# Local-attention block on one core: output projection in three reduced-precision passes, first layer's weight preparation moved into the stage before, and the first sequence's squares placed ahead of the decay tables

## The chip, the cores and the metric

The kernel runs on one core of one Trainium2 chip. The metric is the device time of one execution in microseconds; for a changed kernel it is compared with the kernel before on the same chip.

## The reference

The input is 8 sequences of 512 tokens with 128 features. The computation, cut to what matters here:

```python
xn = layernorm(x)
x  = x + retention(xn) + transformer(xn)     # stage 1 and stage 2 here
xn = layernorm(x)
x  = x + softmax_attention(xn) + mlp(xn)     # stages 3 and 4

def transformer(x):                          # DEPTH = 6 layers, 16 heads of 64, INNER = 1024
    for i in range(6):
        x = attn_layer(shift_tokens(x), Wqkv[i], q_scale[i], k_scale[i], Wo[i]) + x
        x = ffn_layer(shift_tokens(x), ...) + x

def attn_layer(x, Wqkv, qs, ksc, Wo):
    q, k, v = split(x @ Wqkv)                # 128 -> 3 * 1024
    q, k = l2norm(q) * qs, l2norm(k) * ksc   # then rotary with a scale
    out = local_attention(q, k, v)           # windows of 32 that look back one window
    return out @ Wo                          # 1024 -> 128: the output projection

def retention(x):                            # 16 heads, S = gamma * S + v k, gamma = sigmoid(log_gamma)
    ...                                      # needs powers of gamma: the decay tables
```

## The kernel before

Features lie on the 128 partitions, tokens along the free dimension; `xa` holds the stream of all 4096 tokens. Four stages follow one another, each an own block with a barrier at its end: `retention_stage`, `transformer_stage`, the softmax attention and the MLP. In each stage every engine has a program written out by hand: a loop over periods, in which each engine does its share of several sequences or tiles at different distances, and semaphores between them.

**Retention.** Each sequence takes four periods u. Two sequences ahead of the main work, `mean`, `center`, `square_x`, `variance`, `inverse_deviation`, `correction` (VectorE) and `normalize` (GpSimd) make the layer norm. ScalarE's program begins with the decay work, and only behind it enters the loop: it waits for VectorE's preparation of `gam`, takes Exp and Ln of it, and makes the decay tables (16 activations on L655 and three more). VectorE's program begins with a wait for all 12 constant loads. The order list in front of the loops hands out two PSUM banks in turn.

**Transformer.** A tile is 128 tokens; there are 6 layers x 8 sequences x 4 tiles = 192, and the loop variable t has one period for each. In period t TensorE computes the scores of tile t (L1476), projects q and k of tile t+2 and v of tile t+1 (`passes`, L1434), turns several things, weighs values (`weigh`, L1519), and in every second period runs `output(h)` for a pair of tiles (96 times). Every fourth period has the hidden layer of one sequence (`hidden`, L1567), the one after it `mlp_output` (L1574), then `final` on VectorE (L1721). The two banks `PT` are handed out in the order list `turns`; a matmul that takes a bank first waits, in `emptied`, until the item two places before it was read out.

The projections of q, k and v are exact to about fp32 in three passes over halves: ScalarE copies the operand to a `F32R` tensor (`high_weights`, `high_x`; the high half), GpSimd subtracts to get the low half (`low_weights`, `low_x`), and `passes` adds high x high, low x high and high x low in one bank. The output projection instead is a plain fp32 matmul:

```python
for a in range(PAIRS):          # 8
    last = nc.tensor.matmul(bank(("wo", h))[:, 0:2 * TILE], wo[:, a, :], ot[:, a, :],
                            start=(a == 0), stop=(a == PAIRS - 1))
```

Its operand `ot` is written by ScalarE in `copy_result` from the banks ("on", n, f). All loads of a layer's weights go through SyncE's queue; those of layer 0 are issued at the stage's start (`load_raw(0)`, ..., `load_wo(0)`, `load_mlp(0)`), ahead of the first load of x (`shifted_x`), and `high_weights`/`low_weights` of layer 0 run in periods -3 and -2.

Of the kernel before, what the change touches and what calls it, by code (L numbers as in the profile page):

```python
# [19 lines left out]
SEQS = 8  # L20
# [83 lines left out]
def retention_stage(nc, ps, sem, w, xn, xr, kept, ones, eps, ident):  # L104
# [6 lines left out]

    with ExitStack() as c:
# [56 lines left out]
        neg_ready = sem("ret_neg_ready")  # L169
        exp_ready = sem("ret_exp_ready")  # L170
        gamma_ready = sem("ret_gamma_ready")
        ln_ready = sem("ret_ln_ready")
        power_done = sem("ret_power_done")
# [89 lines left out]
        with nc.Block() as block:  # L263

            @block.sync
            def _(sp):
# [19 lines left out]
            def _(pool):  # L286
# [41 lines left out]
                for u in range(-2 * PASSES, TOTAL + 3):  # L328
# [11 lines left out]
                    if p == 2 and is_seq(b - 1):  # L340
                        residual(b - 1)

# [121 lines left out]
            def _(dve):  # L464
# [73 lines left out]
                nc.vector.tensor_scalar(gam[:, :], gam[:, :], -80.0, None, ALU.max).then_inc(neg_ready, 1)  # L538
# [9 lines left out]
                nc.vector.tensor_scalar(gam[:, :], gam[:, :], 2.0 ** -64, None, ALU.max).then_inc(gamma_ready, 1)  # L548
                nc.vector.memset(vz[:, :, :, :], 0.0).then_inc(vz_zeroed, 1)
                dve.wait_ge(power_done, 1)  # L550
# [6 lines left out]
                for u in range(-2 * PASSES, TOTAL + 2):  # L557
# [11 lines left out]
                    if p == 2 and is_seq(b + 2):  # L569
                        correction(b + 2)  # L570
# [4 lines left out]
            def _(act):  # L575
# [76 lines left out]
                nc.scalar.activation(lng[:, :], gam[:, :], ACT.Ln).then_inc(ln_ready, 1)  # L652
                act.wait_ge(ln_ready, 1)
# [4 lines left out]
                nc.scalar.activation(kdec[:, :], lng[:, 0:HEADS], ACT.Exp, scale=left[:, 0:1]).then_inc(power_done, 1)  # L658
                for u in range(-2 * PASSES, TOTAL + 2):
# [10 lines left out]
                    if p == 0 and is_seq(b + 2):  # L670
                        square_x(b + 2)
# [6 lines left out]
                    if p == 2 and is_seq(b + 2):  # L678
# [381 lines left out]
def transformer_stage(nc, ps, sem, w, xa, ones, eps, ident):  # L1060
# [6 lines left out]
    with ExitStack() as c:  # L1067
# [6 lines left out]
        whi = sb("whi", [128, 3 * INNER], F32R)  # L1074
        wlo = sb("wlo", [128, 3 * INNER], F32R)
        wraw = sb("wraw", [128, 3 * INNER])
        wo = sb("wo", [128, PAIRS, 128])
# [11 lines left out]
        pick = sb("pick", [32, 2, CH], F32R)  # L1089
# [22 lines left out]
        ot = sb("ot", [128, PAIRS, 2 * TILE])  # L1112
        xf = sb("xf", [128, L])
        xc = sb("xc", [128, L])
        xsq = sb("xsq", [128, L])
        rst = sb("rst", [128, L])
        cor = sb("cor", [128, L])
# [5 lines left out]
        wraw_loaded = sem("tr_wraw_loaded")  # L1123
# [3 lines left out]
        whi_ready = [sem(f"tr_whi_ready_{i}") for i in "qkv"]  # L1127
        wlo_ready = [sem(f"tr_wlo_ready_{i}") for i in "qkv"]
# [28 lines left out]
        on_ready = sem("tr_on_ready")  # L1157
        ot_ready = sem("tr_ot_ready")
        xb_ready = sem("tr_xb_ready")
# [101 lines left out]
        with nc.Block() as block:  # L1261

            @block.sync
            def _(sp):
                def load_raw(l):
                    if l:
                        for i in range(3):
                            sp.wait_ge(wlo_ready[i], l)
# [8 lines left out]
                def load_wo(l):  # L1277
                    if l:
                        sp.wait_ge(xb_ready, 2 * SEQS * l)
                    sp.dma_start(wo[:, :, :].rearrange("p a b -> p (a b)"),  # L1280
# [44 lines left out]
                load_raw(0)  # L1325
# [1045 lines left out]
```

## Time and profile before

| what | value |
|---|---|
| median of 3 runs | 4518.24 us (4501.77 to 4518.69) |
| the profiled execution | 4515.73 us |
| its span (first to last instruction) | 4513.5 us |
| mean granted TensorE clock in the span | 0.959 of 2.4 GHz |
| TensorE matmul busy | 4049.5 us, 90% of the span |
| VectorE, ScalarE, GpSimd busy | 2952.2, 2690.6, 2415.2 us |

Busy time is the union of an engine's instructions. A matmul's duration in the trace includes its way through the array, so consecutive matmuls overlap; what a stream of them costs is read from their starts. An fp32 matmul stands in the trace as two records, one with `F32R` operands as one.

### The profile page before, as it was taken

Reading aid. Unit: us, or ns where it says so; the run is one execution under the profiler, and the core shown is the slowest. Engines: PE = TensorE matmul, PEld = TensorE weight load, DVE = VectorE, ACT = ScalarE, POOL = GpSimd, SP = SyncE. Lnnn points to the kernel's source line nnn. Section 1 sums busy time; section 2 is a strip of 40 time slices with the busy share of each in tenths; the row PEclk is TensorE's granted clock in tenths of the full one; section 3 lists DMA queues with packets and bytes.
Section 4 is the critical chain, followed back from the end, with each engine's and each line's share of the span. In section 5 each row is a group of like instructions: output and inputs, shape, how many; then the busy total and the mean of one; then the engine's idle time right before and its main releaser. Section 6 shows DMA issues by size and latency. Waiting matters only on the chain. (4 is left out here: it accounts for less than half of the span.)

```text
span 4513.5 us, 159955 instructions
## 1 busy us (share of the span) xinstructions
PE 4049.5 (90%) x69386; PEld 2706.1 (60%) x69386; DVE 2952.2 (65%) x4406; ACT 2690.6 (60%) x4867; POOL 2415.2 (54%) x2162
## 2 busy tenths in 40 slices
PE   6789999999999999999999999999999995588887
PEld 4556676666666666766666666666666662122223
DVE  4566666767666666666666666666666764477755
ACT  5455666666666666666666656666656663266665
POOL 3375656656566666566665656666666650211105
PEclk9989999999999999999999999999999997599978
DMA  0123222332222322223222232222232221211100
GB/s 27 54 59 82 61 69 60 77 81 66 64 63 69 87 70 62 70 58 97 64 63 64 63 88 66 71 63 67 65 79 60 68 62 31 42 26 25 28 11 23
DMA packets 163965, 271.59 MB, mean 60 GB/s; under 512 B 40228, under 2 KB 49444, under 8 KB 162244
## 3 DMA queue, kind: packets, MB, share of 16 engines
q1 hardware_dynamic: 163272, 261.39, 23.2%
q8 instruction: 552, 9.04, 0.9%
q14 instruction: 141, 1.16, 0.1%
HBM read 23.96 MB, written 4.19 MB: 6 GB/s over the span
## 5 line engine op out<-in xcount | busy, mean ns | idle before, releaser
L1377 POOL TENSOR_TENSOR tr_qm<-tr_qm,tr_qn 128x1024 f32<-128x1024 f32 x384 | 907.1, 2373 | 324.6 <-DVE tr_qn L1654 324.3
L1767 ACT ACTIVATE tr_sqr<-ps 128x512 f32<-128x512 f32 x768 | 457.3, 596 | 653.6 <-PE ps L1434 620.3
L1371 POOL TENSOR_TENSOR tr_qm<-tr_qm,tr_rn 128x1024 f32<-128x1024 f32 x384 | 723.8, 1906 | 15.1
L1434 PE MATMUL ps<-tr_whi,tr_xhi 128*128 128x512 f32 x1152 | 561.0, 487 | 34.4 <-POOL tr_wlo L1392 23.1
L1651 DVE TENSOR_TENSOR tr_qm<-ps,tr_rope 128x512 f32<-128x512 f32 x768 | 526.6, 686 | 74.8 <-ACT tr_sqr L1767 55.3
L1654 DVE TENSOR_TENSOR tr_qn<-ps,tr_rope 128x512 f32<-128x512 f32 x768 | 521.9, 680 | 0.0
L1536 PE MATMUL ps<-ident,tr_qm 128*128 128x128 f32 x3072 | 431.5, 281 | 55.8 <-ACT tr_pt L1793 47.5
L1662 DVE TENSOR_REDUCE tr_ss<-tr_sqr 128x16 f32<-128x1024 f32 x384 | 463.5, 1207 | 0.0
L1671 DVE TENSOR_REDUCE tr_nmx<-ps 128x8 f32<-128x512 f32 x384 | 247.3, 686 | 328.3 <-PE ps L1476 328.3
L1793 ACT ACTIVATE tr_pt<-ps 128x512 f32<-128x512 f32 x384 | 209.1, 595 | 421.5 <-PE ps L1503 421.5
L1434 PE MATMUL ps<-tr_wlo,tr_xhi 128*128 128x512 f32 x1152 | 458.7, 398 | 0.9 <-issue 0.9
L1434 PE MATMUL ps<-tr_whi,tr_xlo 128*128 128x512 f32 x1152 | 458.7, 398 | 0.0
L977 DVE TENSOR_REDUCE sm_nmax<-ps 128x1 f32<-128x512 f32 x512 | 320.4, 682 | 176.4 <-PE ps L901 176.4
L1536 PEld LDWEIGHTS ps<-ident,tr_qm 128*128 128x128 f32 x3072 | 340.0, 141 | 156.4 <-ACT tr_pt L1793 94.6
L1034 ACT ACTIVATE sm_pt<-ps 128x512 f32<-128x512 f32 x512 | 276.0, 600 | 173.4 <-PE ps L912 173.1
L1546 PE MATMUL ps<-tr_ot,tr_wo 128*128 128x256 f32 x1536 | 347.3, 379 | 0.0
L1476 PEld LDWEIGHTS ps<-tr_kt,tr_qt 64*32 64x32 f32 x24576 | 274.9, 105 | 119.4 <-issue 115.9
L1476 PE MATMUL ps<-tr_kt,tr_qt 64*32 64x64 f32 x24576 | 315.0, 225 | 29.9 <-issue 29.7
L1546 PEld LDWEIGHTS ps<-tr_ot,tr_wo 128*128 128x128 f32 x1536 | 291.9, 190 | 62.4 <-issue 12.0
L1519 PEld LDWEIGHTS ps<-tr_v,tr_pt 64*32 64x32 f32 x24576 | 259.0, 105 | 109.2 <-issue 108.7
L1434 PEld LDWEIGHTS ps<-tr_whi,tr_xhi 128*128 128x128 f32 x1152 | 218.2, 189 | 166.9 <-issue 125.1
L1567 PE MATMUL ps<-tr_xc,tr_w 128*128 128x512 f32 (+1 forms) x576 | 280.6, 610 | 38.9 <-ACT tr_kt L1811 28.6
(235 smaller groups left out, 7352.3 us busy)
## 6 DMA issues: line engine op xcount, KB each, us to landing
tr_v<-tr_tv SPq DMA_DIRECT2D x1152, 128.0 KB
tr_v<-tr_tv SPq DMA_DIRECT2D x672, 64.0 KB
tr_wraw<-in_tr_wqkv SPq DMA_DIRECT2D x6, 1536.0 KB
tr_xs<-xa SPq DMA_DIRECT2D x48, 128.0 KB, 2.4
tr_xf<-xa SPq DMA_DIRECT2D x48, 128.0 KB, 2.3
tr_xs<-xa SPq DMA_DIRECT2D x48, 127.8 KB, 3.0
tr_xf<-xa SPq DMA_DIRECT2D x48, 127.8 KB, 2.3
sm_qs<-sm_hi SPq DMA_DIRECT2D x64, 64.0 KB
```

The lines of the kernel that those rows point to most:

```text
L977: nc.vector.tensor_reduce(nmax[:, q % 2, r * TPS + i:r * TPS + i + 1], PM[n % RING], AX.X, ALU.max, negate=True).then_inc(max_done, 1)
L1371: nc.gpsimd.tensor_tensor(x, x, rn[:, n % 2, i, :].unsqueeze(2).broadcast_to([128, HEADS, DH]), ALU.mult).then_inc(scaled, 1)
L1377: nc.gpsimd.tensor_tensor(x, x, qn[:, 2 * i:2 * i + 2, :], ALU.add).then_inc(add_done, 1)
L1434: last = nc.tensor.matmul(out, x[:, par, tokens], wt[:, col:col + CH], start=(k == 0), stop=(k == 2))
L1476: last = nc.tensor.matmul(PS[e][wi * WIN:(wi + 1) * WIN, hp * 2 * WIN:(hp + 1) * 2 * WIN], qt[r, hp, wi * WIN:(wi + 1) * WIN], kt[r, hp, t ...
L1536: last = nc.tensor.transpose(bank(("qk", n, i))[:, a * 128:(a + 1) * 128], qm[:, n % 2, i, a * 128:(a + 1) * 128], ident[:, :])
L1546: last = nc.tensor.matmul(bank(("wo", h))[:, 0:2 * TILE], wo[:, a, :], ot[:, a, :], start=(a == 0), stop=(a == PAIRS - 1))
L1567: nc.tensor.matmul(bank((kind, j, i))[0:HW[i], :], w1[:, at:at + HW[i]], xc[:, :], start=True, stop=True).then_inc(turn_done, 1)
L1651: nc.vector.tensor_tensor(heads(qm[:, n % 2, i, :]), heads(PK[i % 2]), cos.unsqueeze(1).broadcast_to([128, 8, DH]), ALU.mult)
L1654: nc.vector.tensor_tensor(qn[:, i, :].rearrange("p (h a d) -> p h a d", a=2, d=DH // 2), swapped, sin.rearrange("p (a d) -> p a d", a=2).u ...
L1662: nc.vector.tensor_reduce(ss[:, n % 2, i, :], sqr[:, 2 * i:2 * i + 2, :].rearrange("p a (h d) -> p (a h) d", d=DH), AX.X, ALU.add).then_in ...
L1767: nc.scalar.activation(sqr[:, i, :], PK[i % 2], ACT.Square).then_inc(sq_done, 1)
```

## The change

Three parts.

1. **Output projection over halves.** `copy_result` (ScalarE) now writes the high half `othi` (`F32R`); a new VectorE step `low_result(n, f)` (two for each tile, behind `rotate(t + 2, 1)`) subtracts it from the same bank into `otlo`. Bank and matmul now wait for this step (`ot_ready`). `output(h)` issues 24 matmuls with `F32R` operands where 8 in fp32 stood. The weights `wo` are loaded into the freed `wraw` in the first period of a layer, and split there by `high_wo` (ScalarE) and `low_wo` (GpSimd) in the third.
2. **First layer's q, k, v weights.** `wraw`, `whi`, `wlo` live outside of both stages. Their load is issued in the retention behind the loads of x; the three copies and three subtractions run in the fourth period of some of the retention's sequences. In the transformer the loads of `wraw` and `wo` no longer stand in front of the first x, and `low_weights`, `high_weights` begin with layer 1. `xsq` shares its storage with `rst`, and the constant `pick` shrinks to 32 x 2 x 8, read with a broadcast.
3. **Order at the retention's start.** VectorE clears `vz` and does `center(0)` before it waits for the constants; ScalarE loads one table that has Ln and Exp, does `square_x(0)` first, then the Exp of `gam`, `inverse_deviation(0)`, and then the decay tables. VectorE's `correction(0)` comes before its wait for them.

```diff
@@ retention, SyncE and GpSimd
                 for b in range(1, SEQS):
                     load_x(b)
+                sp.dma_start(wraw[:, :], w["tr_wqkv"][0:128, :]).then_inc(wraw_loaded, 16)
...
+                    if p == 3 and b in (4, 5, 6):
+                        i = (1, 0, 2)[b - 4]
+                        cols = slice(i * INNER, (i + 1) * INNER)
+                        pool.wait_ge(whi_ready[i], 1)
+                        nc.gpsimd.tensor_tensor(wlo[:, cols], wraw[:, cols], whi[:, cols].bitcast(FP32),
+                                                ALU.subtract).then_inc(wlo_ready[i], 1)
@@ retention, VectorE
+                nc.vector.memset(vz[:, :, :, :], 0.0).then_inc(vz_zeroed, 1)
+                center(0)
                 dve.wait_ge(loaded, LOADS)
...
-                center(0)
-                dve.wait_ge(exp_ready, 1)
+                dve.wait_ge(exps_done, 1)
...
-                nc.vector.memset(vz[:, :, :, :], 0.0).then_inc(vz_zeroed, 1)
-                dve.wait_ge(power_done, 1)
+                correction(0)
+                dve.wait_ge(exps_done, 3)
@@ retention, ScalarE
-                act.wait_ge(neg_ready, 1)
-                nc.scalar.activation(gam[:, :], gam[:, :], ACT.Exp).then_inc(exp_ready, 1)
-                act.wait_ge(gamma_ready, 1)
+                nc.scalar.preload_act_table_set("natural_log_exp_and_others")
+                square_x(0)
+                act.wait_ge(gam_ready, 1)
+                nc.scalar.activation(gam[:, :], gam[:, :], ACT.Exp).then_inc(exps_done, 1)
+                inverse_deviation(0)
+                act.wait_ge(gam_ready, 2)
...
+                    if p == 3 and b in (2, 3, 4):
+                        i = (1, 0, 2)[b - 2]
+                        act.wait_ge(wraw_loaded, 16)
+                        nc.scalar.activation(whi[:, i * INNER:(i + 1) * INNER], wraw[:, i * INNER:(i + 1) * INNER],
+                                             ACT.Copy).then_inc(whi_ready[i], 1)
@@ transformer, SyncE
-                load_raw(0)
                 load_scales(0)
...
-                load_wo(0)
                 load_mlp(0)
...
-                    if 0 < l < DEPTH and rest == 2:
+                    if 0 <= l < DEPTH and rest == 0:
                         load_wo(l)
@@ transformer, TensorE
                     for a in range(PAIRS):
-                        last = nc.tensor.matmul(bank(("wo", h))[:, 0:2 * TILE], wo[:, a, :], ot[:, a, :],
-                                                start=(a == 0), stop=(a == PAIRS - 1))
+                        for k, (wt, o) in enumerate(((wohi, othi), (wohi, otlo), (wolo, othi))):
+                            last = nc.tensor.matmul(bank(("wo", h))[:, 0:2 * TILE], wt[:, a, :], o[:, a, :],
+                                                    start=(a == 0 and k == 0), stop=(a == PAIRS - 1 and k == 2))
@@ transformer, VectorE
+                def low_result(n, f):
+                    dve.wait_ge(othi_ready, 2 * n + f + 1)
+                    o = (slice(None), slice(4 * f, 4 * f + 4), slice(n % 2 * TILE, (n % 2 + 1) * TILE))
+                    nc.vector.tensor_tensor(otlo[o], bank(("on", n, f)).rearrange("p (i t) -> p i t", t=TILE),
+                                            othi[o].bitcast(FP32), ALU.subtract).then_inc(ot_ready, 1)
...
                         rotate(t + 2, 1)
+                    if is_tile(t - 2):
+                        low_result(t - 2, 0)
+                        low_result(t - 2, 1)
+                    if is_tile(t + 2):
                         sum_squares(t + 2, 0)
@@ transformer, ScalarE (GpSimd has low_wo at the same place)
+                def high_wo(l):
+                    act.wait_ge(wo_loaded, 16 * (l + 1))
+                    if l:
+                        act.wait_ge(xb_ready, 2 * SEQS * l)
+                    nc.scalar.activation(wohi[:, :, :], woraw, ACT.Copy).then_inc(wohi_ready, 1)
...
+                    if 0 <= l < DEPTH and rest == 2:
+                        high_wo(l)
                     l, rest = divmod(t + 3, SEQS * TPS)
-                    if 0 <= l < DEPTH and rest == 0:
+                    if 0 < l < DEPTH and rest == 0:
                         high_weights(l, 1)
```

## Rows read from the trace of the kernel before

**Rows 1.** The page, busy time by engine.
```profile
PE 4049.5 (90%) x69386; PEld 2706.1 (60%) x69386; DVE 2952.2 (65%) x4406; ACT 2690.6 (60%) x4867; POOL 2415.2 (54%) x2162
```

**Rows 2.** Stretches: start:end, length, busy time by engine, PEclk, DMA share, GB/s.
```profile
210.00:220.00 10.00, 0.00 (x0) 0.00 (x0) 0.26 (x3) 0.00 (x0) 1.20 (x2) 0.50 0.82 286
...
253.80:3700.00 3446.20, 3274.46 (x61285) 2339.42 (x61286) 2354.07 (x3429) 2137.49 (x3885) 2142.54 (x1956) 1.00 0.27 70
...
1009.90:1083.10 73.20, 69.74 (x1299) 49.87 (x1298) 49.77 (x72) 45.04 (x82) 44.48 (x42) 1.00 0.27 66
```

**Rows 3.** Waits, whole span: waiting, waited for; us in total, times, longest.
```profile
DVE xa L1695 <- PE ps L1546: 270.3, 96, 4.3
```

**Rows 4.** Timeline of PE matmuls around one output projection: start, us, instruction.
```profile
1006.46 3.62 PE L1546 MATMUL ps<-tr_ot,tr_wo 128*128 128x256 f32 x16
1009.91 0.59 PE L1469 MATMUL ps<-tr_mask,tr_identb 128*128 128x512 bf16 x2
...
1012.26 0.40 PE L1434 MATMUL ps<-tr_whi,tr_xlo 128*128 128x512 f32 x1
...
1013.20 0.39 PE L1434 MATMUL ps<-tr_wlo,tr_xhi 128*128 128x512 f32 x1
```

**Rows 5.** Timeline of PE in the retention: matmuls of 64 columns.
```profile
190.07 1.77 PE L387 MATMUL ps<-ret_qd,ret_held 128*128 128x64 f32 x14
```

**Rows 6.** Timeline of PE at half clock, the transformer's first projections.
```profile
230.79 0.63 PE L1434 MATMUL ps<-tr_wlo,tr_xhi 128*128 128x512 f32 x1
231.21 0.63 PE L1434 MATMUL ps<-tr_whi,tr_xhi 128*128 128x512 f32 x1
```

**Rows 7.** Timeline of DVE, then PE, in a period with mlp_output.
```profile
1069.81 1.21 DVE L1662 TENSOR_REDUCE tr_ss<-tr_sqr 128x16 f32<-128x1024 f32 x1
1071.16 0.69 DVE L1651 TENSOR_TENSOR tr_qm<-ps,tr_rope 128x512 f32<-128x512 f32 x1
...
1073.79 0.75 DVE L1721 SCALAR_TENSOR_TENSOR xa<-ps,tr_b,xa 128x512 f32<-128x512 f32 x1
1075.20 1.29 DVE L1687 TENSOR_TENSOR tr_on<-ps,tr_rr 128x512 f32<-128x512 f32 x2 [0.66 <-PE ps L1519]
```
```profile
1075.10 1.09 PE L1503 MATMUL ps<-ident,tr_pw 128*128 128x128 f32 x8
```

**Rows 8.** Timeline of the first 28 us; in brackets the idle time before, and its releaser.
```profile
4.18 2.07 PE L395 MATMUL ps<-xr,ones 128*128 128x512 f32 x2 [4.18 <-DMA xr<-in_x]
...
9.97 0.18 DVE L538 TENSOR_SCALAR ret_gam<-ret_gam 128x17 f32<-128x17 f32 x1
...
13.63 3.92 ACT L655 ACTIVATE ret_decay<-ret_lag,ret_lng 128x64 f32<-128x64 f32 x16
...
18.08 0.61 ACT L599 ACTIVATE ret_xsq<-xa 128x512 f32<-128x512 f32 x1
...
20.86 0.69 ACT L605 ACTIVATE ret_rst<-ps,eps 128x512 f32<-128x512 f32 x1 [0.86 <-PE ps L400]
21.58 0.63 ACT L607 ACTIVATE ret_rst<-ret_rst 128x512 f32<-128x512 f32 x1
...
27.98 3.75 PE L409 MATMUL ps<-ret_wkv,xa 128*128 128x256 f32 x8 [7.16 <-POOL xa L322]
```

**Rows 9.** Timeline of the transformer's start.
```profile
217.74 0.56 SPq L1297 DMA_DIRECT2D tr_xs<-xa  x1
...
225.38 0.63 ACT L1826 ACTIVATE tr_xhi<-tr_xs 128x512 fp32r<-128x512 f32 x1 [1.54 <-DMA tr_xs<-xa]
...
229.80 0.76 PE L1434 MATMUL ps<-tr_whi,tr_xhi 128*128 128x512 f32 x1 [23.10 <-POOL tr_wlo L1392]
...
242.81 2.36 POOL L1392 TENSOR_TENSOR tr_wlo<-tr_wraw,tr_whi 128x1024 fp32r<-128x1024 f32 x1 [1.55 <-ACT tr_whi L1836]
...
248.37 1.97 PE L1536 MATMUL ps<-ident,tr_qm 128*128 128x128 f32 x8 [0.86 <-POOL tr_qm L1371]
```

**Rows 10.** Timeline of POOL in a middle sequence of the retention.
```profile
140.81 1.27 POOL L291 TENSOR_TENSOR ret_qd<-ret_q,ret_qdec 128x512 f32<-128x512 f32 x1 [8.42 <-ACT ret_q L621]
```

More of the change, by code:

```diff
@@ L100, in _, with retention_stage @@
                                          bias=eps[:, 0:1]).then_inc(std_done, 1)
-def retention_stage(nc, ps, sem, w, xn, xr, kept, ones, eps, ident):
+def retention_stage(nc, ps, sem, w, xn, xr, kept, ones, eps, ident, first):
+    wraw, whi, wlo, wraw_loaded, whi_ready, wlo_ready = first
     with ExitStack() as c:
@@ L568, in _ @@
                         sum_squares(b + 1)
-                    if p == 2 and is_seq(b + 2):
+                    if p == 2 and 0 < b + 2 < SEQS:
                         correction(b + 2)
@@ L657, in _ @@
                 nc.scalar.activation(over[:, :], ahead[:, HALF - 1:HALF], ACT.Exp, scale=lng[:, HEADS:HEADS + 1])
-                nc.scalar.activation(kdec[:, :], lng[:, 0:HEADS], ACT.Exp, scale=left[:, 0:1]).then_inc(power_done, 1)
+                nc.scalar.activation(kdec[:, :], lng[:, 0:HEADS], ACT.Exp, scale=left[:, 0:1]).then_inc(exps_done, 1)
                 for u in range(-2 * PASSES, TOTAL + 2):
@@ L669, in _ @@
                         square(b + 1)
-                    if p == 0 and is_seq(b + 2):
+                    if p == 0 and 0 < b + 2 < SEQS:
                         square_x(b + 2)
@@ L677, in _ @@
                         deviation(b + 1)
-                    if p == 2 and is_seq(b + 2):
+                    if p == 2 and 0 < b + 2 < SEQS:
                         nc.scalar.preload_act_table_set("natural_log_exp_and_others")
@@ L1057, in _, with transformer_stage @@
                             exponential(u, i)
-def transformer_stage(nc, ps, sem, w, xa, ones, eps, ident):
+def transformer_stage(nc, ps, sem, w, xa, ones, eps, ident, first):
     with ExitStack() as c:
@@ L1073, in transformer_stage @@
         FIRST_PERIOD, PERIODS = -5, NT + 6
[L1074 to L1077, printed above, removed]
+        wraw, whi, wlo, wraw_loaded, whi_ready, wlo_ready = first
+        woraw = wraw[:, 0:INNER].rearrange("p (a b) -> p a b", b=128)
+        wohi = sb("wohi", [128, PAIRS, 128], F32R)
+        wolo = sb("wolo", [128, PAIRS, 128], F32R)
         w1 = sb("w1", [128, 2 * HID])
@@ L1088, in transformer_stage @@
         mask = sb("mask", [128, 2, CH], BF16)
-        pick = sb("pick", [32, 2, CH], F32R)
+        pick = sb("pick", [32, 2, PAIRS], F32R)
         xs = sb("xs", [128, L])
@@ L1266, in load_raw @@
                     if l:
-                        for i in range(3):
-                            sp.wait_ge(wlo_ready[i], l)
+                        sp.wait_ge(wolo_ready, l)
                     sp.dma_start(wraw[:, :], w["tr_wqkv"][l * 128:(l + 1) * 128, :]).then_inc(wraw_loaded, 16)
@@ L1277, in load_wo @@
                 def load_wo(l):
-                    if l:
-                        sp.wait_ge(xb_ready, 2 * SEQS * l)
-                    sp.dma_start(wo[:, :, :].rearrange("p a b -> p (a b)"),
+                    for i in range(3):
+                        sp.wait_ge(wlo_ready[i], l + 1)
+                    sp.dma_start(wraw[:, 0:INNER],
                                  w["tr_wo"][l * 128:(l + 1) * 128, :]).then_inc(wo_loaded, 16)
@@ L1420, in _ @@
                         low_x((t + 4) // TPS)
+                    l, rest = divmod(t, SEQS * TPS)
+                    if 0 <= l < DEPTH and rest == 2:
+                        low_wo(l)
                     l, rest = divmod(t + 3, SEQS * TPS)
-                    if 0 <= l < DEPTH and rest == 0:
+                    if 0 < l < DEPTH and rest == 0:
                         low_weights(l, 1)
                         low_weights(l, 0)
-                    if 0 <= l < DEPTH and rest == 1:
+                    if 0 < l < DEPTH and rest == 1:
                         low_weights(l, 2)
@@ L1493, in shift @@
                     for e in range(2):
-                        last = nc.tensor.matmul(PS[e], mt[:, :], pick[:, e, :], start=False, stop=True,
+                        last = nc.tensor.matmul(PS[e], mt[:, :],
+                                                pick[:, e, :].unsqueeze(2).broadcast_to([32, PAIRS, 2 * WIN]), start=False, stop=True,
                                                 skip_group_check=True)
@@ L2215, in plain @@
             return lambda i: buf[:, bass.ds(i * L, L)]
+        weights = ctx.enter_context(ExitStack())
+        wraw = weights.enter_context(nc.sbuf_tensor("tr_wraw", [128, 3 * INNER], FP32))
+        whi = weights.enter_context(nc.sbuf_tensor("tr_whi", [128, 3 * INNER], F32R))
+        wlo = weights.enter_context(nc.sbuf_tensor("tr_wlo", [128, 3 * INNER], F32R))
+        first = (wraw, whi, wlo, sem("tr_wraw_loaded"), [sem(f"tr_whi_ready_{i}") for i in "qkv"],
+                 [sem(f"tr_wlo_ready_{i}") for i in "qkv"])
         with ExitStack() as part:
@@ L2226, in _ @@
                     nc.vector.memset(eps[:, :], LN_EPS)
-            retention_stage(nc, ps, sem, w, plain(xa), plain(xr), kept, ones, eps, ident)
-        transformer_stage(nc, ps, sem, w, xa, ones, eps, ident)
+            retention_stage(nc, ps, sem, w, plain(xa), plain(xr), kept, ones, eps, ident, first)
+        transformer_stage(nc, ps, sem, w, xa, ones, eps, ident, first)
+        weights.close()
         with ExitStack() as part:
```

53 lines of the change are left out of this document (30 added, 23 removed).

## The prediction

> **What bounds the kernel now.** I read the busy times first: TensorE is busy for 90% of the span, the next engine for 65% [rows 1]. An average over four stages says little, so the stretches came next [rows 2]: from 253.8 to 3700 us the transformer runs, at full clock, with TensorE busy 3274 of 3446 us and no other engine over 2354. That stretch is three quarters of the time, and every change to the output projection is worth what it is worth there. One cycle of four periods (a sequence) takes 73.2 us, with 69.7 of TensorE, 49.8 of VectorE, 45.0 of ScalarE and 44.5 of GpSimd. The waits say the same from the other side: all 96 residual additions on VectorE wait for the output projection, 2.8 us each on average [rows 3]. So in this stage time that TensorE no longer needs comes off the span, as long as nothing else becomes late. The other two places are the ones in which TensorE stands still: the first 28 us [rows 8] and the transformer's start, where it does nothing at all from 210 to 220 us while the loads move 286 GB/s [rows 2], and begins at 229.80 [rows 9].
>
> **The output projection.** Removed are 8 fp32 matmuls of 256 columns. They start at 1006.46, the next line starts at 1009.91 [rows 4]: 3.45 us, or 0.216 for each of 16 records. Added are 24 matmuls of 256 columns with F32R operands. No row shows that form, so it is bounded. From above the nearest is L1434, the same operands with 512 columns: from 1012.26 to 1013.20 there are four gaps, 0.235 each, for 512 columns [rows 4]. If all of that goes by the column, 256 columns take 0.1175. If it is the time of 512 columns at 2.4 GHz (0.213) and a fixed rest of 0.022, 256 take 0.107 + 0.022 = 0.129. From below, the weight load: the 14 records of L387 carry only 64 columns each with full 128x128 weights, and take (1.77 - 0.28) / 13 = 0.115 each including a longer first gap, 0.112 without it [rows 5]; that is a weight load, and 24 matmuls have 24 of them. At half clock the same F32R form takes 0.42 to 0.43 [rows 6], which is 512 columns at 1.2 GHz (0.427) with no rest at all; a fixed rest would have shown there, so I lean to the lower values and take 0.122. As a pessimistic end I let weight load and stream interfere by more than they do at 512 columns, 0.14, twice the 0.022 and some more.
>
> At 0.122 one projection takes 24 x 0.122 = 2.93 us, so 0.52 less, and 96 of them save 50 us. Ends: 0.112 saves (3.45 - 2.69) x 96 = 73 us, 0.14 saves (3.45 - 3.36) x 96 = 9 us.
>
> The Trainium skill's page "TensorE: Matmul & The Clock Gate" (Part 2, Back-to-back issue gap) gives N/2.4 + 2.5 ns for a warm matmul, and P/1.2 ns for a weight load beside it. By that rule 512 columns would take 216 ns and 256 columns 109; the rows show 235 ns for 512 [rows 4], so the rule does not hold for this form as it stands. By it the projection would take 2.6 us, a saving of about 80 us; the sum does not use it.
>
> **What it adds elsewhere.** VectorE gets two subtractions a tile, each 128x512 with one operand in PSUM. The like instruction L1687 stands at 1.29 us for two [rows 7], 1.2 of it occupied: 4.8 us in a cycle where VectorE has 49.8 of 73.2. They stand behind `rotate(t+2, 1)`, so project 2 and 3, which wait for rotates 0 and 1, are not touched. Queued behind them are the sum of squares, rotates 2 and 3, `final`, the normalization of `on` and the sum of weights. The tightest wait is in the period with `mlp_output`: `final` must have read its bank before the second half of the turns on L1503 may write it. Now `final` ends at 1074.54; the turns start at 1075.10, eight of them in 1.09 us [rows 7], so the fifth comes at about 1075.54: a slack of 1.0. The subtractions shift VectorE by 1.2 less its gaps of 0.14 at 1071.02 and 0.14 at 1073.65 [rows 7], so 0.92: nothing is lost, at worst 0.3 us x 48 = 14 us if the shift is 1.3. I book 2 us. The banks of "on" come free about 1.5 us later, and are wanted at 1071.0 at the earliest by `mlp_output`, where the first subtraction would end near 1070.5. The copies on ScalarE keep their size. Per layer, `high_wo` (1.0) and `low_wo` (2.4 as L1392 [rows 9]) come in once in eight cycles, on engines with over 25 us of room in each; the load of `wo` goes behind a wait that is over by then. Nothing. Should any of them not be covered, it is 6 x 2.4 = 14 us at most.
>
> **The retention's start.** Now `square_x(0)` waits behind the decay tables and starts at 18.08, TensorE's first rows at 27.98 [rows 8]. After: the mean is done at 6.25, `center(0)` ends at 7.0 (the clearing of `vz`, 3.7 us, fits before it), the squares at 7.6, the variance 2.1 later at 9.7. ScalarE then waits for the constants: `gam` is ready at 10.15, its Exp ends at 10.4, and Ln and Exp of the variance (0.69 + 0.63) end at 11.8, where now they end at 22.2. Everything from there to TensorE's rows hangs on it, so the gain is 10.4 us. The decay tables (3.92 and 0.7) end near 16.7, before TensorE's rows at 17.6 lead to anything that wants them. Ends: 6, if the constants or the one table load are 4 us later than I read them, and 11.
>
> The six new steps in the retention cost about 1 us on ScalarE (whose copies of like size stand before the subtraction of [rows 9]) and 2.4 on GpSimd a sequence; GpSimd idles 8.4 at that place [rows 10]. Nothing; uncovered it would be 3 x 2.4 = 7 us.
>
> **The transformer's start.** The first x is loaded at 217.74 and used at 225.38, since the queue has 1.5 MB of `wraw` and 0.5 MB of `wo` ahead of it; TensorE begins at 229.80 [rows 9]. Without the two the issue comes 0.85 earlier, and about 1.8 MB are left, which at the 286 GB/s of that stretch [rows 2] are over by 217.5: x lands about 3 us behind its issue, near 220.5. High half 0.63, low half 1.27, so TensorE begins near 222.5: 7.2 us. Further on, the v weights' copy no longer holds up ScalarE's squares, nor its subtraction (2.36 at 242.81) GpSimd's scaling, for which TensorE waits at 248.37 [rows 9]: 1.9 us. Together 9, ends 6 and 12.
>
> **Sum.** 50 - 2 + 10.4 + 9 = 67 us. 4515.7 - 67 = 4449, the profiled execution being 2.5 below the median; I forecast 4450.
>
> **The rivals.**
>
> *A. The weight load is not hidden at 256 columns (ends slower).* At 512 columns the next load has 0.213 us of stream to hide behind; at 256 columns only 0.107, less than the 0.112 that it takes [rows 5]. If load and stream then follow one another, a matmul takes 0.112 + 0.107 = 0.219, one projection 5.26 us, 1.8 more than now: 96 x 1.8 = 174 us more, less 19 from the starts, about 4670. It turns the change into a loss from 0.152 us a matmul on, (3.45 + 19.4/96) / 24. For it: the forms with 512 columns cannot show it. Against it: L1546 itself hides each load behind 0.213, and the retention's 64 columns show load and short stream at 0.112 together, not 0.112 + 0.053. Chance 0.08.
>
> *B. VectorE or a bank becomes late.* The 1.2 us a tile appear in the cycle, because what follows in VectorE's queue is wanted. If half of it appears, 192 x 0.6 = 115 us more, which ends near 4565; a tenth of it, 23 us, near 4473. For it: five steps stand behind the new ones. Against: the idle of 23 us a cycle on VectorE, and the slacks above. Chance 0.12, mostly in its mild form.
>
> *C. Only the starts count.* The projection takes as long as before (0.14 and over), 4490 to 4497. Chance 0.08.
>
> *D. The weight load and the columns alone set the pace.* 0.112 a matmul, the saving 73 us, near 4426; it is what the page's rule above comes close to. Chance 0.17.
>
> *Mine*, 0.117 to 0.130 a matmul and both starts, 4436 to 4468: 0.55.
>
> **How the numbers follow.** The range reaches from D's value, with the larger starts, 4421, to the pessimistic matmul, 4488, and leaves out A, the strong form of B and the end of C. Within 0.5% of 4518 means within 22.6 us, about what can be told from no change: faster than 4495.6 are mine, D, most of B and C, 0.87; the same 0.05; slower 0.08, of which A is nearly all.
>
> **What would show it.** In the profile after: 24 records of the output line in about 3 us, a start-to-start time of 0.12; the cycle at 72.2 instead of 73.2; the fifth turn on L1503's place not later than its fourth plus 0.11; TensorE's first rows near 17.6; and 5.6 us from the issue of the first x to the first projection, which are 12.1 now. The forecast is wrong if that matmul takes 0.14 or more, or if TensorE now waits for VectorE in each period.

## The result and the profile after

The changed kernel takes 4453.4 us (median of 4 runs, 4452.28 to 4460.75) where the kernel before takes 4518.5 (4 runs, 4501.77 to 4521.07): a ratio of 0.987, with an interval of 0.984 to 0.989. That is 65 us less. The profiled execution took 4453.36 us with a span of 4451.3, so 62.2 us less than the span before. The forecast was 4450.

Busy time by engine, from the page of the changed kernel [rows 1]:

```profile
PE 3982.7 (89%) x69962; PEld 2703.1 (61%) x70154; DVE 3161.9 (71%) x4790; ACT 2691.3 (60%) x4870; POOL 2434.7 (55%) x2168
```

VectorE gained 210 us of busy time, and still the span follows TensorE, whose busy time fell by 67. That fall reads too large: 192 matmul records are missing after (the two counts of the line differ), all of them of the mask's line, which has 384 weight loads and 192 matmuls; so the saving is read from starts, below.

Stretches of the changed kernel, in the columns of [rows 2]: the gap between the stages, the transformer, and two neighbouring cycles of four periods:

```profile
205.00:215.00 10.00, 0.00 (x0) 0.00 (x0) 1.83 (x9) 2.13 (x3) 2.35 (x3) 0.50 0.55 170
236.80:3640.00 3403.20, 3208.72 (x61842) 2333.93 (x62030) 2552.39 (x3806) 2142.43 (x3891) 2161.61 (x1962) 1.00 0.28 71
```
```profile
980.90:1051.10 70.20, 67.69 (x1311) 49.27 (x1314) 53.79 (x80) 45.13 (x82) 44.63 (x42) 1.00 0.27 68
1051.10:1124.20 73.10, 68.25 (x1311) 49.60 (x1314) 53.79 (x80) 44.98 (x82) 44.66 (x42) 1.00 0.27 65
```

TensorE still fills the stage. Two neighbouring cycles differ by 2.9 us, so one cycle shows nothing of a saving of 1 us; over all 188 stretches of four periods, from score to score, the median went from 72.87 to 71.86. VectorE has 53.8 us a cycle where it had 49.8.

The output projection of the changed kernel, TensorE's timeline [rows 4]:

```profile
1048.07 0.28 PE L1569 MATMUL ps<-tr_othi,tr_wohi 128*128 128x256 f32 x1
1048.19 0.28 PE L1569 MATMUL ps<-tr_otlo,tr_wohi 128*128 128x256 f32 x1
1048.31 0.28 PE L1569 MATMUL ps<-tr_othi,tr_wolo 128*128 128x256 f32 x1
...
1050.83 0.28 PE L1569 MATMUL ps<-tr_othi,tr_wolo 128*128 128x256 f32 x1
1051.18 0.38 PE L1490 MATMUL ps<-tr_mask,tr_identb 128*128 128x512 bf16 x1
```

The 24 records stand 0.120 apart: 23 gaps from 1048.07 to 1050.83. Over all 96 projections the median gap is 0.120. The mean is 0.1196 if the first gap of 48 projections is left out: there the first record stands 0.03 behind the last one of the fp32 matmul ahead of it and the next record 0.52 behind that, and the two gaps together are what the two records take in turn (0.43 and 0.12). So a projection takes 24 x 0.1196 = 2.87 us where it took 3.45. The wait that belongs to it [rows 3] fell as well:

```profile
DVE xa L1724 <- PE ps L1569: 211.6, 96, 3.7
```

VectorE in a period with `mlp_output`, and TensorE's turns behind it [rows 7]:

```profile
1042.92 0.74 DVE L1750 SCALAR_TENSOR_TENSOR xa<-ps,tr_b,xa 128x512 f32<-128x512 f32 x1
1043.47 1.09 PE L1525 MATMUL ps<-ident,tr_pw 128*128 128x128 f32 x8
1043.58 1.29 DVE L1710 TENSOR_TENSOR tr_on<-ps,tr_rr 128x512 f32<-128x512 f32 x2
```

`final` (L1750 here, L1721 in [rows 7]) now ends after the turns have begun. From its end to the start of the fifth turn, the one that needs it, it is 1.05 us before and 0.28 to 0.31 after, in all of the 46 periods that have turns behind `final` (the last two have none). The fifth turn comes 0.11 after the fourth, on its place.

The first 18 us of the changed kernel [rows 8]:

```profile
6.48 0.69 DVE L533 TENSOR_TENSOR xa<-xr,ps 128x512 f32<-128x512 f32 x1 [0.40 <-PE ps L401]
7.20 0.63 ACT L606 ACTIVATE ret_xsq<-xa 128x512 f32<-128x512 f32 x1 [4.50 <-DVE xa L533]
7.88 2.08 PE L406 MATMUL ps<-ret_xsq,ones 128*128 128x512 f32 x2 [1.52 <-ACT ret_xsq L606]
10.38 0.22 ACT L659 ACTIVATE ret_gam<-ret_gam 128x17 f32<-128x17 f32 x1 [2.56 <-DVE ret_gam L546]
10.51 0.67 ACT L612 ACTIVATE ret_rst<-ps,eps 128x512 f32<-128x512 f32 x1
11.21 0.63 ACT L614 ACTIVATE ret_rst<-ret_rst 128x512 f32<-128x512 f32 x1
11.98 3.93 ACT L665 ACTIVATE ret_decay<-ret_lag,ret_lng 128x64 f32<-128x64 f32 x16
17.52 1.62 PE L415 MATMUL ps<-ret_wkv,xa 128*128 128x256 f32 x3 [7.56 <-POOL xa L322]
```

The squares come 10.9 us sooner, and TensorE's rows start at 17.52, 10.46 us sooner.

The transformer's start [rows 9]:

```profile
204.94 0.33 SPq L1289 DMA_DIRECT2D tr_qks<-in_tr_qks  x1
...
210.06 0.55 SPq L1312 DMA_DIRECT2D tr_xs<-xa  x1
...
213.09 0.63 ACT L1859 ACTIVATE tr_xhi<-tr_xs 128x512 fp32r<-128x512 f32 x1 [0.72 <-DMA tr_xs<-xa]
213.80 1.26 POOL L1399 TENSOR_TENSOR tr_xlo<-tr_xs,tr_xhi 128x512 fp32r<-128x512 f32 x1 [7.65 <-ACT tr_xhi L1859]
...
215.16 0.76 PE L1455 MATMUL ps<-tr_whi,tr_xhi 128*128 128x512 f32 x1 [14.62 <-POOL tr_xlo L1399]
```

x is used 3.0 us after its issue, where that took 7.6 [rows 9], and from the issue to the first projection it is 5.1 us instead of 12.1. But this stage begins only about 6.2 us sooner, not 10.46. The missing part lies at the retention's end, where TensorE runs a stretch at half clock. The retention's last sequence, in the order of time:

```profile
174.19 4.11 DVE L512 TENSOR_TENSOR ret_vz<-ret_kv,ret_krs 128x128 f32<-128x128 f32 x4
175.55 2.40 POOL L346 TENSOR_TENSOR tr_wlo<-tr_wraw,tr_whi 128x1024 fp32r<-128x1024 f32 x1
...
178.23 2.47 DVE L484 TENSOR_TENSOR ret_at<-ps,ret_decay 128x512 f32<-128x512 f32 x4
179.56 1.71 PE L381 MATMUL ps<-ret_at,ret_vz 64*32 64x64 f32 x64 [1.36 <-DVE ret_at L484]
...
181.20 3.25 PE L393 MATMUL ps<-ret_qd,ret_held 128*128 128x64 f32 x14
```

The 14 matmuls of 64 columns (L393; L387 in [rows 5]) take 3.25 us where they took 1.77: half clock, granted from 179.9 to 190.1. Before, no such stretch stood in the last sequence. The last output projection of the retention starts at 199.44 against 205.60 before, 6.16 us sooner.

Where the 62.2 us of the span came from, read from both traces. A score's start is read here and below at the matmul of the mask just in front of it; of its two records the first is missing in some traces, which makes 0.2 us:

| stretch | before | after | saved |
|---|---|---|---|
| to TensorE's first rows | 27.98 | 17.52 | 10.5 |
| from there to the retention's last output projection | 177.6 | 181.9 | -4.3 |
| from there to the transformer's first score | 48.2 | 37.3 | 10.9 |
| first score to last score | 3469.8 | 3426.1 | 43.8 |
| last score to the end | 789.8 | 788.5 | 1.3 |

### The profile page after: what moved, and what is told of

It reads as the page before. It is cut to its first block and busy times, and to the rows that moved or that the text cites. A ratio compares the mean times of both kernels' runs of the same rounds, so it can differ in the third digit from the quotient of the medians.

```text
span 4451.3 us, 161745 instructions
## 1 busy us (share of the span) xinstructions
PE 3982.7 (89%) x69962; PEld 2703.1 (61%) x70154; DVE 3161.9 (71%) x4790; ACT 2691.3 (60%) x4870; POOL 2434.7 (55%) x2168
## 5 line engine op out<-in xcount | busy, mean ns | idle before, releaser
L1455 PE MATMUL ps<-tr_whi,tr_xhi 128*128 128x512 f32 x1152 | 559.9, 486 | 27.6 <-POOL tr_xlo L1399 14.6
L1541 PE MATMUL ps<-tr_v,tr_pt 64*32 64x64 f32 x24576 | 296.3, 227 | 22.1 <-issue 22.1
L1806 ACT ACTIVATE tr_tv<-ps 128x512 f32<-128x512 f32 x384 | 229.6, 598 | 72.1 <-PE ps L1455 57.6
```

Source lines behind the costliest of these rows:

```text
L1455: last = nc.tensor.matmul(out, x[:, par, tokens], wt[:, col:col + CH], start=(k == 0), stop=(k == 2))
L1541: last = nc.tensor.matmul(PV[f][wi * WIN:(wi + 1) * WIN, cols], pt[r, e, i, wi * WIN:(wi + 1) * WIN], v2[r, n % 2, wi, cols], start=True, ...
```

## The experiments

### One part at a time

Three kernels have one part of the change each. The smaller `pick` and the shared `xsq`, described under part 2, are in both the first and the second of them.

```diff
@@ p1_output: wohi, wolo, othi, otlo, low_result, high_wo, low_wo, 24 matmuls; in the rest the order and the loads of before
+                        for k, (wt, o) in enumerate(((wohi, othi), (wohi, otlo), (wolo, othi))):
@@ p2_weights: early load of wraw, copies and subtractions in the retention; load_wo(0) in the third period
+                sp.dma_start(wraw[:, :], w["tr_wqkv"][0:128, :]).then_inc(wraw_loaded, 16)
@@ p3_order: the retention's start alone
+                center(0)
                 dve.wait_ge(loaded, LOADS)
```

> Part 1 alone: the output projection in three passes over halves; the first layer's weights and the order at the start stay as before. My theory: TensorE's own time is what counts. In the trace after, a projection costs 2.88 us instead of 3.45, so 96 of them save 55 us; I expect 40 to 55 less than before, and no change ahead of the first score. Rival, irregular losses: after the change the transformer's regular periods are 55 us shorter in sum, but only 44 arrive; if the loss of 11 belongs to part 1 (VectorE's longer queue at each layer's start, and TensorE's clock falling there), this kernel shows it too, with some 44 less than before and half-clock windows at the layers' starts; if it belongs to the shifted start, this kernel saves the full 55. Rival, VectorE: if the new subtractions were wanted in time, the saving would be under 30.

> Part 2 alone: the first layer's q, k and v weights are loaded and split during the retention; output projection and order as before (the smaller pick and the shared xsq are in). My theory: the gain is the time from the transformer's first load to its first score, 42.7 us before and 31.8 in the changed kernel. wo is again loaded at the third period, behind nothing. I expect 11 us less there and 9 to 13 less in all, of which up to 3 from the second matmul of each shift (0.320 instead of 0.335 us). Rival, GpSimd or ScalarE late in the retention: the retention gets longer by up to 7 us, and the total gain is 4 to 6. Rival, chance of the clock: the retention loses 5 us at its end as in the changed kernel if the half-clock window there comes from this part.

> Part 3 alone: the first sequence's squares ahead of the decay work. My theory: TensorE's first rows start at 17.5 us instead of 28.0, and everything behind moves up by 10.5; total 10 less. Rival, the clock: in the changed kernel the last sequence of the retention ran 10 us at half clock (179.9 to 190.1) and gave 4.9 us back; if that comes from the shift of the start against the chip's clock windows, it shows here too, and the total is 5 to 6 less. If it does not show here, it belongs to part 2 or to chance.

| kernel | time, us | ratio to before (interval) | first score | first to last score |
|---|---|---|---|---|
| before | 4518.5 | | 253.8 | 3469.8 |
| p1_output | 4467.3 | 0.989 (0.986 to 0.992) | 256.1 | 3416.1 |
| p2_weights | 4503.0 | 0.997 (0.995 to 0.998) | 247.5 | 3463.5 |
| p3_order | 4504.5 | 0.997 (0.995 to 0.998) | 244.1 | 3470.9 |
| all three | 4453.4 | 0.987 (0.984 to 0.989) | 236.7 | 3426.1 |

The times are medians, the last two columns are read from one profiled execution each. The kernel before, run again beside these kernels and those further down, had medians of 4519.9 and 4517.5, so times of different rows can be compared.

The output projection alone takes 53.7 us off the transformer, near the forecast of 50 less its cost of 2. With it alone the first score comes 2.3 us later than before, where no change was expected. Part 2 gives 10.3 us from the transformer's first load to its first score, where 11 were expected, but the retention gives 4.0 back, and 6.3 are left. Part 3 gives 9.7 up to the first score. The parts do not add up: their spans save 55.4, 14.3 and 16.0 us, 85.7 in all, and together 62.2. Some 15 us of the difference lie between first and last score, 11.5 behind the last score, where no part changes anything. Up to 3 us of it may be the `pick` that is in two of the kernels (the second expectation above). And these are single executions: the times of part 1 alone spread from 4455.9 to 4476.5, those of part 3 from 4490.1 to 4517.6. By the medians the parts save 80.7 us and all three 65.1, and the interval of part 1 alone is 14 us to either side. So it is not shown that the parts lose by being put together.

Part 2 alone brings the stretch at half clock at the retention's end with it: it stands at 190.5 there, 10.2 us long. Part 1 and part 3 alone have none at that place; but part 1 has one from 201.0, inside the last sequence, and part 3 has 17.1 us from 153.5, in the sixth of the eight sequences, which takes 26.3 us there instead of 19.5. Its first sequence took 6.8 us less than before, so the two nearly cancel. In part 2 alone, VectorE, GpSimd and the stretch:

```profile
184.76 4.12 DVE L515 TENSOR_TENSOR ret_vz<-ret_kv,ret_krs 128x128 f32<-128x128 f32 x4
...
186.13 2.39 POOL L349 TENSOR_TENSOR tr_wlo<-tr_wraw,tr_whi 128x1024 fp32r<-128x1024 f32 x1
```
```profile
190.50:200.70 10.20, 10.20 (x200) 8.12 (x192) 4.30 (x11) 0.66 (x2) 2.09 (x1) 0.50 0.02 3
```

### Is VectorE's cost covered, and by how much?

```diff
                     dve.wait_ge(othi_ready, 2 * n + f + 1)
+                    nc.vector.tensor_reduce(spare[:, n % 2, f, :], bank(("on", n, f)).rearrange("p (h j) -> p h j", j=64),
+                                            AX.X, ALU.max)
```

> The changed kernel with one more VectorE instruction of 128x512 from the same PSUM bank ahead of each of the two subtractions into otlo (its result goes nowhere). It doubles what the change costs VectorE (about 1.2 us more a tile) and delays the release of the bank by as much. Theory of the prediction (the 1.2 us a tile were covered, and the tightest cover is `final`, which now ends 0.29 us ahead of the fifth turn on the line of the mask's turns, in every one of the 48 periods; before the change 1.05): the second 1.2 us are not covered there, so TensorE stands about 0.9 us in each of 48 periods and nowhere else as much, 43 us in all, near 4497. Rival B (VectorE is late already in the changed kernel, in all periods): the whole second cost appears in every tile, 192 x 1.2 = 230 us, near 4680; half of it, near 4570. Rival that VectorE never matters: 0 to 5 us, near 4456.

It took 4494.4 us (4492.7 to 4497.17), 41 us more than the changed kernel; between first and last score it is 41.4 us more. The period with `mlp_output`, TensorE and VectorE:

```profile
1052.24 0.65 PE L1526 MATMUL ps<-ident,tr_pw 128*128 128x128 f32 x4
1052.62 0.74 DVE L1753 SCALAR_TENSOR_TENSOR xa<-ps,tr_b,xa 128x512 f32<-128x512 f32 x1
...
1053.42 0.66 PE L1526 MATMUL ps<-ident,tr_pw 128*128 128x128 f32 x4 [0.53 <-DVE xa L1753]
```
```profile
PE ps L1526 <- DVE xa L1753: 24.2, 46, 0.5
```

The eight turns are now four and four. The fifth starts 0.80 after the fourth, where the changed kernel has 0.11: 0.69 us lost, 32 us over the 46 periods. In the changed kernel that wait does not exist. The other 9 to 10 us were not traced to a place. So the first 1.2 us a tile were covered, the slack that was left was 0.29 us, and the place named in the prediction is the one where cover ends first. Had nothing been covered, the second 1.2 us would have cost 230 us.

### Is there a floor under a matmul?

```diff
-                    for a in range(PAIRS):
+                    for e in range(2):
+                        cols = slice(e * TILE, (e + 1) * TILE)
+                        for a in range(PAIRS):
...
-                            last = nc.tensor.matmul(bank(("wo", h))[:, 0:2 * TILE], wt[:, a, :], o[:, a, :],
+                                last = nc.tensor.matmul(bank(("wo", h))[:, cols], wt[:, a, :], o[:, a, cols],
```

> The changed kernel with the output projection in 48 F32R matmuls of 128 columns where it has 24 of 256: the same columns, twice the weight loads. If the weight load sets a floor of 0.112 us a matmul, as the retention's 64-column matmuls show it, one projection takes 48 x 0.112 = 5.4 us, 2.5 more, and 96 of them 240 us: near 4690; the records of the line are then 0.112 apart. If the stream alone sets the pace (0.12 a 256 columns, 0.06 a 128), the projection stays at 2.9 us and the time at 4453. If load and stream follow one another (rival A), a record takes 0.112 + 0.053 = 0.165, one projection 7.9 us, and the time is near 4930.

It took 4678.9 us (4670.11 to 4683.86), a ratio of 1.035 (1.033 to 1.037) to the kernel before. The records of the line:

```profile
1096.52 0.28 PE L1571 MATMUL ps<-tr_otlo,tr_wohi 128*128 128x128 f32 x1
1096.64 0.27 PE L1571 MATMUL ps<-tr_othi,tr_wolo 128*128 128x128 f32 x1
...
1101.66 0.27 PE L1571 MATMUL ps<-tr_othi,tr_wolo 128*128 128x128 f32 x1
```

46 gaps from 1096.52 to 1101.66 are 0.112 each, where 128 columns alone would be 0.053. That is the 0.112 of L387 [rows 5] again, with twice its columns: the pace does not follow the columns streamed any more, and both forms load 128 columns of weights. That the weight load is this floor is inferred from it; load and stream, at any rate, do not follow one another, which would take 0.165. It is no floor for every matmul: the retention's 64 small matmuls with 32 columns of weights (L375 of the kernel before) take 1.10 us together. First to last score is 3654.8 us, 228.7 more than after, 2.38 for each projection: 48 x 0.1115 - 2.87 is 2.5.

### Periods in which TensorE waits for the rope tables

The saving of 56 us by the matmuls' own starts, (3.45 - 2.87) x 96, came to 43.8 between first and last score. In the changed kernel's transformer nine stretches of 3.4 us run at half clock, five before. Five of the nine begin in the period in which the rope tables of the layers 1 to 5 are made (a sixth in that period of the last layer, which makes none). The start of one of the five, GpSimd, VectorE and TensorE, and the stretch itself:

```profile
1917.97 2.39 POOL L1405 TENSOR_TENSOR tr_wlo<-tr_wraw,tr_whi 128x1024 fp32r<-128x1024 f32 x1
...
1919.80 0.85 DVE L1656 TENSOR_TENSOR tr_rope<-tr_base,tr_qks 128x256 f32<-128x256 f32 x1
...
1923.37 0.47 PE L1455 MATMUL ps<-tr_whi,tr_xhi 128*128 128x512 f32 x1 [1.24 <-DVE tr_qn L1677]
...
1925.12 0.63 PE L1455 MATMUL ps<-tr_whi,tr_xlo 128*128 128x512 f32 x1
```
```profile
1924.10:1927.50 3.40, 3.22 (x106) 2.22 (x109) 3.40 (x6) 1.20 (x2) 3.40 (x2) 0.50 0.00 0
```

The six table instructions stand on VectorE ahead of rotate 0; TensorE wants the bank that rotate 0 and 1 read, waits 1.24 us (1.24 to 1.32 in the five layers), and the clock falls. The same wait was there before, 0.80 to 0.88 us, with half clock behind it in one of the five layers. With part 1 alone it is 1.25 to 1.28, as in the changed kernel, and half clock follows in two of the five only. Before, and with part 1 alone:

```profile
1964.07 0.47 PE L1434 MATMUL ps<-tr_whi,tr_xhi 128*128 128x512 f32 x1 [0.83 <-DVE tr_qn L1654]
```
```profile
2516.27 0.47 PE L1439 MATMUL ps<-tr_whi,tr_xhi 128*128 128x512 f32 x1 [1.25 <-DVE tr_qn L1661]
```

So the change made the wait longer by some 0.4 us; whether the clock falls behind it is not settled by its length. The next kernel makes the tables one period earlier, behind the rest of VectorE's work there.

```diff
-                        if (t + 2) % (SEQS * TPS) == 0:
-                            rope_tables(layer_of(t + 2))
+                        if t == -2:
+                            rope_tables(0)
...
+                    if is_tile(t + 3) and t + 3 > 0 and (t + 3) % (SEQS * TPS) == 0:
+                        rope_tables(layer_of(t + 3))
```

> The changed kernel, with VectorE's six instructions of rope_tables for layers 1 to 5 moved from the head of the period in which they are needed (in front of rotate 0) to the end of the period before, ahead of center and correction. In the trace after, TensorE stands for 1.2 to 1.8 us at that place in each of five layers and its clock falls to half for 3.4 us right behind. My theory: that is the cause of the half-clock window once a layer; with the tables early, both go, 2 to 4 us a layer, 10 to 18 us less than the changed kernel, and the five windows at half clock are gone. Rival: the stall is short enough to be made up and the clock falls anyway, 0 to 5 less. Other side: VectorE is late at the end of the period before, and nothing or up to 5 us more.

It took 4435.0 us (4431.87 to 4436.25), 0.981 of before (0.979 to 0.984), 18 less than the changed kernel. First to last score is 3408.5, 17.6 less; two half-clock stretches are left there, none in that period. The tables now lie beside work that TensorE does not wait for:

```profile
1911.60 0.36 DVE L1656 TENSOR_TENSOR tr_rope<-tr_base,tr_qks 128x256 f32<-128x256 f32 x1
...
1914.54 4.72 POOL L1405 TENSOR_TENSOR tr_wlo<-tr_wraw,tr_whi 128x1024 fp32r<-128x1024 f32 x2 [3.90 <-ACT tr_whi L1871]
```

The five periods with tables of layers 1 to 5 were together 15.2 us over the median of their kind before this edit and 3.2 after it, 12 of the 17.6 us. In the kernel before the change they were already 9.9 us over it. So only some 5 us of what this edit wins is saving that the change had lost there; the larger part is a cost that the kernel before had too.

### The stretch at half clock in the retention

On top of the last kernel, the three subtractions come one sequence sooner.

```diff
-                    if p == 3 and b in (4, 5, 6):
-                        i = (1, 0, 2)[b - 4]
+                    if p == 3 and b in (3, 4, 5):
+                        i = (1, 0, 2)[b - 3]
```

> The kernel with the rope tables a period early (4435 us) and, besides, GpSimd's three subtractions of the first layer's weights one sequence sooner in the retention (b in 3, 4, 5 instead of 4, 5, 6). In the changed kernel the third of them runs beside VectorE's `values` of the last sequence, whose four instructions take 4.11 us there and 1.97 before the change; TensorE then stands 1.36 us and its clock is granted at half from 179.9 to 190.1 us. Theory: the pairing of the two is the cause. Then `values` takes 1.97 again, the half-clock stretch at 180 is gone, the retention's last output projection comes near 195.5 instead of 199.95, and the time is 3 to 5 us less, 4430 to 4432. Rival: the stretch at half clock comes from something else that part 2 adds (ScalarE's copies, the load): it stays, and the time is 4435 again.

It took 4429.9 us (4420.48 to 4441.56), 0.981 of before (0.979 to 0.983): its times overlap those of the kernel without the edit. The mechanism shows in single instructions. `values` in the last sequence (four instructions; shortest, median and longest in ns), in the changed kernel and here:

```profile
L512 DVE TENSOR_TENSOR ret_vz<-ret_kv,ret_krs x4: 276/816/2434, 174.2 to 178.0; 128x128 f32<-128x128 f32 x4
```
```profile
L512 DVE TENSOR_TENSOR ret_vz<-ret_kv,ret_krs x4: 276/279/1362, 173.2 to 174.9; 128x128 f32<-128x128 f32 x4
```

The one of 2.43 us was as long as GpSimd's subtraction beside it (2.40) and takes 0.28 without it. So the first half of the theory holds: the pairing held VectorE up, and TensorE behind it, and the stretch at 180 is gone. The second half fails: another stretch at half clock now begins at 189.0, after TensorE stood still 1.44 us for nothing that the profile shows, and lasts into the transformer, 44.4 us:

```profile
187.67 0.91 PE L362 MATMUL ps<-ret_q,ret_kz 32*64 32x64 f32 x43 [1.44 <-issue]
188.51 2.31 PE L381 MATMUL ps<-ret_at,ret_vz 64*32 64x64 f32 x85
```

The last output projection starts at 197.18 instead of 199.24 in the kernel without the edit: 2.1 us sooner, not 4.

That idle time and the stretch behind it do not come from part 2. The kernel with part 1 alone, whose retention has the steps and the order of before, has both at the same place; the kernel before has the idle time, but no stretch at half clock behind it. Part 1 alone, then before:

```profile
199.41 0.91 PE L354 MATMUL ps<-ret_q,ret_kz 32*64 32x64 f32 x43 [1.17 <-issue]
...
204.83 3.25 PE L385 MATMUL ps<-ret_qd,ret_held 128*128 128x64 f32 x14
```
```profile
198.74 0.91 PE L356 MATMUL ps<-ret_q,ret_kz 32*64 32x64 f32 x43 [0.89 <-issue]
```

The retention's last two sequences, from output projection to output projection, and the whole from TensorE's first rows to the last of them, in us:

| kernel | subtraction beside `values` of the last sequence | last but one | last | whole |
|---|---|---|---|---|
| before | no | 14.0 | 11.7 | 177.6 |
| p1_output | no | 14.5 | 14.9 | 181.2 |
| p3_order | no | 14.6 | 12.2 | 178.7 |
| wlo_sooner | no | 13.9 | 15.4 | 180.0 |
| p2_weights | yes | 19.3 | 10.9 | 181.7 |
| all three | yes | 19.3 | 11.3 | 181.9 |

With the pairing the last but one takes about 5 us more, and the last is then 0.4 to 0.8 us shorter than before; without it, the last takes 3 to 4 us more in two kernels of four. So the pairing is shown as a cause of the stretch at 180, but not what it costs the retention in the end: between under 1 us (against part 1 alone) and 4.3 us (against before). What causes the idle time before 187.67, and what lets the clock fall behind it in some kernels, stays open.

## Why the prediction was right, and where its terms were off

**The bound.** Right: time that TensorE no longer needs in the transformer came off the span.

**The output projection, 0.122 us a matmul.** Measured 0.1196, between my value and that of rival D (0.112), and almost all column time: it lies between the two readings of the 512-column rows, 0.1175 (all of it goes by the column) and 0.129 (a fixed rest). By itself that is (3.45 - 2.87) x 96 = 56 us instead of 50. Part 1 alone saved 53.7 in the transformer in its profiled execution, and in that of all three parts 43.8 arrived. The prediction had no term for this: a saving in the regular period need not arrive in those periods where TensorE waits for something else. The rope tables are such a place, as moving them showed, but they explain only some 5 of the 12 us: their five periods were 9.9 us over the median before and 15.2 after. With part 1 alone they were 13.2 over it, and yet 53.7 arrived. The rest was not taken apart, and with executions of one kernel up to 20 us apart it may in part be scatter.

**VectorE, 2 us.** Right in place, and the 2 us were not spent. I had a shift of 0.92 and a slack of 1.0; they are 0.76 and 1.05, and 0.29 is left. Rival B was wrong as a forecast for this change and right as a danger: of a second cost of the same size 41 us appeared.

**Rival A, the load not hidden,** is excluded: 0.12 and not 0.219 a matmul, and 0.112 even at 128 columns. **Rival D** had the floor right but not what decides at 256 columns: the larger of the floor (0.112) and the columns with their small addition (0.1196). The rule for an isolated matmul's gap on the Trainium skill's page "TensorE: Matmul & The Clock Gate" (Part 2, Back-to-back issue gap), N/2.4 + 2.5 ns, gives 109 ns for this matmul; the trace has 120 and does not agree. Its rule for the weight load (LDWEIGHTS, P/1.2 ns, so 107 for 128 columns) is near the floor of 112 that the 128-column experiment shows.

**The retention's start, 10.4 us.** Right at TensorE's first rows (17.52 against 17.6 forecast, 10.46 us), and each step of the chain came within 0.3 of the time given.

**The six steps in the retention, "nothing".** This is the step that failed. It rested on GpSimd's idle time in a middle sequence [rows 10]. In the last sequence GpSimd's subtraction met VectorE's `values`. GpSimd had the room; VectorE beside it was the one to pay (one instruction of 2.43 us instead of 0.28), and TensorE and its clock behind it: the last but one sequence takes 19.3 us instead of 14.0. How much of the table's 4.3 us this is stays open: taking the pairing away gave only 2.1 back, since another stretch at half clock came in its place, and part 1 alone, without any of the six steps, lost 3.6 at the retention's end by such a stretch. The Trainium skill's page "SBUF — State Buffer" (Who interferes with whom) says that the port pair shared by the two engines is an exclusive lock, and that a VectorE instruction with two inputs in SBUF contends with a GpSimd instruction that reads SBUF; the trace agrees: 0.28 us became 2.43, the length of the other's instruction.

**The transformer's start, 9 us.** It came to 10.9: 8.5 up to the first projection, counted from the stage's first load (211.09 before, 204.94 after), where I had 7.2, and 2.4 behind it, where I had 1.9. The issue of x came 1.5 us sooner in the stage instead of 0.85, and x took the 3 us that I gave it.

That the sum was within 5 us of the span's saving is partly luck, since errors of both signs met: 6 us more from the matmul, 2 more at the transformer's start, the 2 booked for VectorE not spent, 1.3 behind the last score; against them 4 lost in the retention and 12 that did not arrive in the transformer.

## What to carry to other kernels

Price an F32R matmul with full weights by the larger of a floor (0.112 us here) and its columns; splitting 256 columns into two times 128 cost 2.4 us a projection. When work is put in an engine's idle time, look at which neighbour it will run beside in the first and the last iteration as well as in the middle. And when a saving is multiplied by the number of periods, look for the few periods in which the saving engine waits for another one: here moving six small instructions there gave another 18 us, most of which the kernel before had been losing as well.

## What the runs showed of the hardware that was not expected

- F32R matmuls with full 128x128 weights stand 0.120 us apart at 256 columns and 0.112 at 128 columns, and the retention's 64 columns take 0.112 too [rows 5].
- A VectorE instruction of 0.28 us took 2.43 beside a GpSimd subtraction of 2.40.
- A wait of 1.24 to 1.32 us on TensorE in a stage where it is otherwise full came with 3.4 us at a granted clock of 0.50 in five periods of the changed kernel's transformer, and one of 1.36 in the retention with 10.2 us. The same five waits with part 1 alone (1.25 to 1.28 us) had half clock behind them twice.
- Neighbouring cycles of one stage took 70.2 and 73.1 us.
- The stretches at half clock fall into other sequences and periods from kernel to kernel: the retention from TensorE's first rows to its last output projection took 177.6 us before and 181.2 in p1_output, whose retention has the same steps in the same order.
